# Last scaling of the second quantiser on GpSimd, query factor in the keys, one masking operation, and another merge table for two interleaved streams

## The chip, the cores and the metric

The kernel runs on one core of a Trainium2 chip. The metric is the device time of one launch in microseconds. TensorE, VectorE, ScalarE, GpSimd and SyncE (the last only issues transfers) run their own instruction queues in order and meet by semaphores.

## The reference

Four layers of cross attention and feed-forward are applied to `x` (32 batches of 64 tokens, width 128), each added to it with a gate:

```python
x = x + tanh(g_xattn[0]) * L0_xattn(layernorm(x), ctx, mask, bias)   # a0
x = x + tanh(g_ffn[0])   * L0_ffn(layernorm(x))      # f0: 8 experts choose their top 16 tokens
x = x + tanh(g_xattn[1]) * L1_xattn(layernorm(x), ctx)  # a1: 16 heads of 64, causal
x = x + tanh(g_ffn[1])   * L1_ffn(layernorm(x))      # f1: int8 product
x = x + tanh(g_xattn[2]) * L2_xattn(layernorm(x), ctx, mask2)  # a2: relu squared, normalised
x = x + tanh(g_ffn[2])   * L2_ffn(layernorm(x))      # f2: 31 experts, top 3, and a shared one
x = x + tanh(g_xattn[3]) * L3_xattn(layernorm(x), ctx)  # a3: 16 heads of 8, softmax
x = x + tanh(g_ffn[3])   * L3_ffn(layernorm(x))      # f3: gate, up and down with 4-bit quantisation
```

What the change touches is in a0 and f3:

```python
q = _nan_clamp(q); k = _nan_clamp(k); v = _nan_clamp(v)
logits = einsum('bhqd,bhkd->bhqk', q, k) / sqrt(8) + bias
logits = where(mask == 0, -10000.0, logits)
...
def fake_quant_nvfp4(x, global_scale):      # f3, twice: on x and on the hidden layer
    amax = max(abs(xb), axis=-1)            # blocks of 16
    sc8 = clip(amax / 6 * global_scale, 0, 448).astype(float8_e4m3fn)
    dq = sc8 / global_scale
    a = clip(abs(xb) / safe_dq, 0, 6)
    return sign(xb) * nearest_e2m1(a) * dq  # this last product is "the last scaling"
```

## The kernel before

The 2048 tokens are cut into four pieces of 512 (four tiles of 128 tokens, which are two batches each). There are two slots, 0 and 1; each has its own buffers (`e0`, `pT0`, `arena0` are slot 0's, `e1`, ... slot 1's) and four of the eight PSUM banks (0 to 3 and 4 to 7), and carries one piece through the eight stages a0, f0, a1, f1, a2, f2, a3, f3. This is done in two turns, "turn 0" and "turn 1", so a slot runs through sixteen stages. Slot 1 first prepares the quantised weights (`prep`). Slot 1 is always some stages behind slot 0.

Every engine's work for one slot is a Python generator that yields before each step; a step is a few waits and the instructions behind them. `weave` merges the two slots' generators, per engine, by a string of zeros and ones (`ORDER`): each character says whose next step is issued. The engines are in order, so this table alone sets which slot's instruction stands in front of which. It cannot change the order within a slot.

The stages differ in what they ask for. a1 and f2 are heavy on TensorE. In f2 each of 32 experts takes an up product (L1773), a product that spreads its gates (L1779) and a down product (L1784), with a Gelu on ScalarE (L749) and one multiplication on VectorE (L1341) between. In a0, a2 and a3 scores (L1515, L1741) go through VectorE, GpSimd and ScalarE and are transposed (L1469) for the values (L1477). f3 is mostly VectorE's: `quantise` is a chain of sixteen operations, each waiting for the one before, once on 512 elements a partition (the normed `x`) and twice on 1024 (the hidden layer, two tiles each time). Its steps for the hidden layer:

- `hid` (L1398): up product times Silu of the gate product, two tiles.
- `quantise` (L927 to L972): maximum of each block, its scale in nine small operations, then seven over the whole tile: by the reciprocal, clipping, exponent, rounding.
- `scaled` (L977): the rounded values in `qa` times the block scales, row 1 of `qsm`, into `hq` in bf16. TensorE waits for it, transposes the two tiles (L1863), ScalarE copies them out (L797), and the down products (L1849) follow.

`qa`, `qsm` and `hq` are single: for the second pair of tiles VectorE waits, before it quantises, until `h1` is full, which says that the first pair has been transposed. On TensorE the last gate and up products (`gate_up(3)`) stand behind those transposes.

In a0 `clamp` bounds the projected query in three pieces into `qc`, a predicated copy puts back what the clamp would have altered, and L1066 multiplies by 8 to the power -0.5 into `qs`. ScalarE writes four copies of the clamped keys, each masked to one head of four (`kx`, by `hmask`, a column of ones and zeros). Per tile the bias is added, then L1091 writes -10000 where the mask says so, once for each of the tile's two batches, and the row maximum follows (L1097); GpSimd subtracts it (L498).

GpSimd's other work: the inverse root in each norm (L472 to L487, tiny), the division by the sum in a1 (L506), the mask in a2 (L515), and the weight transfers.

## Time and profile before

| | us |
|---|---|
| median of 3 runs | 1169.2 |
| lowest, highest | 1161.24, 1172.23 |
| the profiled execution, device time | 1165.38 |
| its span, first to last instruction | 1163.4 |
| busy: TensorE, VectorE, ScalarE, GpSimd | 918.7, 655.9, 473.2, 191.7 |

Mean granted TensorE clock 0.846. Busy times are of one engine; what an engine waits for is read from the timeline and the waits. A stretch of the span can be matched to stages by the lines that run in it. From the timeline: slot 1's f1 of turn 1 ends at about 877 us, slot 0's last f2 at about 933, slot 1's last f2 at 1054, slot 1's last a3 at 1109, slot 0's last f3 at 1121.

### The profile page before, as it was taken

Reading aid. Unit: us, or ns where it says so; the run is one execution under the profiler, and the core shown is the slowest. Engines: PE = TensorE matmul, PEld = TensorE weight load, DVE = VectorE, ACT = ScalarE, POOL = GpSimd, SP = SyncE. Lnnn points to the kernel's source line nnn. Section 1 sums busy time; section 2 is a strip of 40 time slices with the busy share of each in tenths; the row PEclk is TensorE's granted clock in tenths of the full one; section 3 lists DMA queues with packets and bytes.
Section 4 is the critical chain, followed back from the end, with each engine's and each line's share of the span. In section 5 each row is a group of like instructions: output and inputs, shape, how many; then the busy total and the mean of one; then the engine's idle time right before and its main releaser. Section 6 shows DMA issues by size and latency. Waiting matters only on the chain.

```text
span 1163.4 us, 17557 instructions
## 1 busy us (share of the span) xinstructions
PE 918.7 (79%) x6936; PEld 622.4 (53%) x6943; DVE 655.9 (56%) x1662; ACT 473.2 (41%) x738; POOL 191.7 (16%) x281
## 2 busy tenths in 40 slices
PE   2176889888889989996875779888889988996821
PEld 1164767766744465344563667766754465543611
DVE  4777653352353365748876695353354345337776
ACT  2031635445343453644422354445443545434411
POOL 3611221123210120001120122023210120001010
PEclk9976798989889988997665799998899957997655
DMA  6600000000000000000000000000000000000000
GB/s 203 244 10 1 10 2 2 1 2 3 1 2 0 1 10 1 1 1 19 1 1 0 10 1 2 1 2 1 1 1 1 1 1 1 1 1 1 1 9 9
DMA packets 10450, 16.25 MB, mean 14 GB/s; under 512 B 2849, under 2 KB 7778, under 8 KB 9858
## 3 DMA queue, kind: packets, MB, share of 16 engines
q0 software_dynamic: 2224, 10.04, 2.4%
q1 hardware_dynamic: 8146, 5.11, 1.7%
q8 instruction: 55, 0.90, 0.3%
q14 instruction: 25, 0.20, 0.1%
HBM read 14.09 MB, written 1.05 MB: 13 GB/s over the span
## 4 chain that ended last, share of the span: by engine, by line
PE 32%; DVE 14%; ACT 5%; POOL 4%; issue 2%; POOLq 0%; DVEq 0%; ACTq 0%
PE bank L1784 6%; PE bank L1773 5%; PE bank L1477 4%; PE bank L1501 2%; PE bank L1642 2%; PE bank L1779 1%; POOL rstd L475 1%; PE bank L1469 1%; PE bank L1515 1%; PE bank L1585 1%; DVE xn L864 1%; DVE stats L855 1%; DVE x L871 1%; PE bank L1685 1%; ACT pT L588 1%
## 5 line engine op out<-in xcount | busy, mean ns | idle before, releaser
L1341 DVE TENSOR_TENSOR pT<-bank,e 128x512 f32<-128x512 f32 x128 | 88.3, 690 | 126.4 <-PE bank L1779 119.3
L749 ACT ACTIVATE e<-bank,bu 128x512 f32<-128x512 f32 x128 | 87.3, 687 | 139.0 <-PE bank L1773 138.9
L1773 PE MATMUL bank<-xnT,wu 128*128 128x512 f32 x256 | 134.9, 611 | 1.0 <-ACT e L749 1.0
L1477 PE MATMUL bank<-vals,pT 128*128 128x36 f32 x768 | 117.1, 317 | 20.8 <-ACT pT L588 16.8
L1477 PEld LDWEIGHTS bank<-vals,pT 128*128 128x128 f32 x768 | 114.4, 235 | 33.5 <-ACT pT L588 18.4
L1784 PE MATMUL bank<-pT,wd 128*128 128x512 f32 x256 | 131.5, 594 | 0.3 <-DVE pT L1341 0.3
L472 POOL TENSOR_SCALAR ve<-mv 128x4 f32<-128x4 f32 x32 | 8.6, 268 | 534.7 <-DVE mv L859 534.1
L1469 PE MATMUL bank<-ident,e 128*128 128x128 f32 x384 | 66.1, 321 | 38.5 <-ACT e L614 24.0
L668 ACT ACTIVATE arena<-bank 128x512 f32<-128x512 f32 x96 | 56.8, 597 | 87.9 <-PE bank L1642 49.6
L588 ACT ACTIVATE pT<-bank 128x512 f32<-128x512 f32 x104 | 58.5, 596 | 62.5 <-PE bank L1469 61.4
L1469 PEld LDWEIGHTS bank<-ident,e 128*128 128x128 f32 x384 | 52.2, 166 | 57.0 <-ACT e L614 29.2
L1773 PEld LDWEIGHTS bank<-xnT,wu 128*128 128x128 f32 x256 | 48.9, 194 | 59.2 <-issue 56.6
L1784 PEld LDWEIGHTS bank<-pT,wd 128*128 128x128 f32 x256 | 48.4, 191 | 38.1 <-issue 33.1
L1515 PE MATMUL bank<-arena 32*64 32x256 f32 x512 | 52.2, 540 | 18.2 <-issue 10.0
L614 ACT ACTIVATE e<-e 128x1024 f32<-128x1024 f32 x32 | 33.8, 1056 | 75.4 <-POOL e L498 61.5
L515 POOL TENSOR_TENSOR e<-e,mask 128x1024 f32<-128x1024 f32 x16 | 37.8, 2362 | 159.6 <-ACT e L735 159.6
L588 ACT ACTIVATE arena<-bank 128x512 f32<-128x512 f32 x56 | 31.3, 597 | 51.6 <-PE bank L1669 21.0
L864 DVE TENSOR_SCALAR xn<-x,mv,rstd 128x128 f32<-128x128 f32 x128 | 35.6, 342 | 29.7 <-POOL rstd L487 29.4
L1779 PE MATMUL bank<-arena,sel 96*128 96x512 bf16 x128 | 49.4, 386 | 1.6 <-DVE pT L1341 1.5
L498 POOL TENSOR_TENSOR e<-e,tops 128x1024 f32<-128x1024 f32 x16 | 30.7, 1922 | 117.7 <-DVE tops L1097 106.7
L588 ACT ACTIVATE xnT<-bank 128x512 f32<-128x512 f32 x36 | 21.4, 596 | 67.4 <-PE bank L1442 41.8
L1442 PE MATMUL bank<-ident,xn 128*128 128x128 f32 x96 | 21.9, 333 | 31.5 <-DVE xn L864 31.5
(300 smaller groups left out, 1702.0 us busy)
## 6 DMA issues: line engine op xcount, KB each, us to landing
wu<-in_wu POOLq DMA_DIRECT2D x1, 1984.0 KB, 8.1
wd<-in_wd POOLq DMA_DIRECT2D x1, 1984.0 KB, 12.3
ctxT<-in_ctxT SPq DMA_DIRECT2D x4, 256.0 KB, 3.2
x<-in_x SPq DMA_DIRECT2D x4, 256.0 KB, 4.8
mask<-in_mask SPq DMA_DIRECT2D x8, 128.0 KB, 3.5
w1f<-in_w1f POOLq DMA_DIRECT2D x1, 1024.0 KB, 6.8
w2f<-in_w2f POOLq DMA_DIRECT2D x1, 1024.0 KB, 8.7
out<-x SPq DMA_DIRECT2D x4, 256.0 KB, 2.3
```

Source lines behind the costliest of these rows:

```text
L515: g.tensor_tensor(u.e[:, t % 3, :].rearrange("p (h q) -> p h q", h=H), u.e[:, t % 3, :].rearrange("p (h q) -> p h q", h=H), u.mask2[:, t, ...
L588: act.activation(dst, c.bank(use)[:, :] if src is None else src, ACT.Copy).then_inc(c.takes(use), 1)
L668: act.activation(dst, c.bank(use)[:, :], ACT.Copy, scale=0.125 if what == "q" else 1.0).then_inc(c.takes(use), 1)
L749: act.activation(u.hb[:, e % 4, :], c.bank(f"up{e}")[:, :], ACT.Gelu, bias=bu2[:, e:e + 1]).then_inc(c.takes(f"up{e}"), 1)
L864: v.tensor_scalar(u.xn[:, t, :], x[:, t, :], u.mv[:, t, 0:1], u.rstd[:, 0, t:t + 1], ALU.subtract, ALU.mult).then_inc(c.sem("xn"), 1)
L1341: v.tensor_tensor(u.hg[:, e % 4, :], c.bank(use)[:, :], u.hb[:, e % 4, :], ALU.mult).then_inc(c.takes(use), 1)
L1469: i = turn(c.bank(use)[:, 128 * hh:128 * hh + 128], u.e[:, t % 3, at:at + 128], ident[:, :])
L1477: i = mm(c.bank(use)[:, 36 * hh:36 * hh + 36], u.pT[:, t % 2, 128 * hh:128 * hh + 128], u.vals[:, t, hh, :, :].rearrange("p b c -> p (b c) ...
L1515: last[i4 % 2] = mm(c.bank(f"s{t}{'ab'[i4 % 2]}")[64 * p:64 * p + 64, 256 * b:256 * b + 256], u.qs[rows, col:col + 64], u.kx[rows, :, col: ...
L1773: mm(c.bank(use)[:, :], wu2[:, e, :], u.xnT[:, :], start=True, stop=True).then_inc(c.fills(use), 1)
L1779: mm(c.bank(use)[:, :], sel[:, e:e + 1].to_broadcast([96, 128]), u.g3T[0:96, :], start=True, stop=True).then_inc(c.fills(use), 1)
L1784: mm(c.bank("acc")[:, :], wd2[:, e, :], u.hg[:, e % 4, :], start=e == 0, stop=False).then_inc(c.sem("down"), 1)
```

## The change

Four things are changed.

1. The last scaling of the hidden layer's quantiser moves from VectorE to GpSimd, in a new generator `f3` there. VectorE signals `rounded` instead. `qa` and `qsm` get second buffers, so the wait for `h1` moves from VectorE, ahead of the quantiser, to GpSimd, ahead of the second scaling. The first quantiser (of `x`) keeps its scaling on VectorE.
2. The factor of the query goes into the columns with which ScalarE masks the keys (`hm8` is `hmask` times 8 to the power -0.5); the query's clamp writes `qs` directly, and the multiplication and its wait are gone.
3. The two batches of a tile are masked by one predicated copy over 1024 elements.
4. The four strings of `ORDER` are others, for all engines.

```diff
-            u.qsm = sb(f"qsm{s}", [128, 5, 64])
+            u.qsm = sb(f"qsm{s}", [128, 2, 5, 64])
...
-            u.qa = part(pT, 0, 1024)
+            u.qa = (part(pT, 0, 1024), part(e, 2048, 1024))
...
+            def f3(u, c):
+                yield from roots(u, c)
+                for P in range(2):
+                    yield
+                    pool.wait_ge(*c.due("rounded", P + 1))
+                    if P == 1:
+                        pool.wait_ge(*c.full("h1"))
+                    g.tensor_tensor(u.hq.rearrange("p r (n c) -> p (r n) c", c=16), u.qa[P].rearrange("p (n c) -> p n c", c=16),
+                                    u.qsm[:, P, 1, 0:64].unsqueeze(2).to_broadcast([128, 64, 16]), ALU.mult).then_inc(c.sem("hq"), 1)
...
-                act.wait_ge(S0["const_in"], 16 * 8)
+                act.wait_ge(S0["consts"], 1)
                 act.wait_ge(*c.due("k_clamped", 1))
                 for j in range(4):
-                    i = act.activation(u.kx[:, j, :], u.kc[0], ACT.Copy, scale=hmask[:, j:j + 1])
+                    i = act.activation(u.kx[:, j, :], u.kc[0], ACT.Copy, scale=hm8[:, j:j + 1])
...
-                yield from clamp(u, u.qr, u.qc, 9.6)
-                d(v.copy_predicated(u.qc[0], u.qc[2].bitcast(I32), u.qr))
-                yield
-                d.wait()
-                v.tensor_scalar(u.qs, u.qc[0], RS8, None, ALU.mult).then_inc(c.sem("qs"), 1)
+                yield from clamp(u, u.qr, (u.qs, u.qc[1], u.qc[2]), 9.6)
+                v.copy_predicated(u.qs, u.qc[2].bitcast(I32), u.qr).then_inc(c.sem("qs"), 1)
...
-                    for b in range(2):
-                        d(v.copy_predicated(of_batch(e, b), u.mask0[:, t, b, :].unsqueeze(1).to_broadcast([128, 8, S]),
-                                            neg[:, 0:1].unsqueeze(2).to_broadcast([128, 8, S])))
+                    d(v.copy_predicated(e.rearrange("p (h n) -> p h n", n=2 * S),
+                                        u.mask0[:, t, :, :].rearrange("p b k -> p (b k)").unsqueeze(1).to_broadcast([128, 8, 2 * S]),
+                                        neg[:, 0:1].unsqueeze(2).to_broadcast([128, 8, 2 * S])))
...
-                    if P == 1:
-                        dve.wait_ge(*c.full("h1"))
-                    yield from quantise(u, u.hid.rearrange("p r n -> p (r n)"), 64, gs[:, 1:2], rgs[:, 1:2],
-                                        u.qa, u.qp, None, at, 0.6)
-                    scaled(u, u.qa, 64, u.hq.rearrange("p r n -> p (r n)")).then_inc(c.sem("hq"), 1)
+                    yield from quantise(u, u.hid.rearrange("p r n -> p (r n)"), 64, gs[:, 1:2], rgs[:, 1:2], u.qa[P], u.qp, P)
+                    dve.sem_inc(c.sem("rounded"), 1)
```

The table itself (its PE string had 1448 characters and has 1448 now, ACT's 886 and 886, DVE's 1197 and 1193, GpSimd's 267 and 275):

```diff
     "pool":
-        "1111000000011111111111111111111110000111111000000111100000011111100011111100000001100000001000100000011111111111"
...
+        "1111000000011111111111111111111110000111111000000111111111100000000111111011010000000000001001111110011111100100"
```

**TensorE, turn 0, at slot 0's f1.** Lines in the changed kernel are up to ten higher. Before, the f1 product of slot 0 (L1727) is followed by slot 1's first a1 tiles (`arena1`, `w1`) and the projections of slot 0's a2 (`w2`):

```order
L1727 MATMUL bank1<-qrhs,arena0 128x128 x4
L1642 MATMUL bank6<-ctxT1,w1 128x128 x4
L1642 MATMUL bank7<-ctxT1,w1 128x128 x4
L1450 MATMUL bank2<-ctxT0,w2 128x512
L1454 MATMUL bank3<-w2,ctxT0 128x128 x4
L1642 MATMUL bank6<-xnT1,w1 128x128 x4
L1642 MATMUL bank7<-xnT1,w1 128x128 x4
L1651 MATMUL bank4<-causal_bf,ident_bf 128x512
```

After it, two `wo1` products of slot 1 (L1689, bank6), the ends of its first two a1 tiles, stand ahead of slot 0's f1 product (L1731); the second of them closely:

```order
L1659 MATMUL bank5<-arena1 64x64 x16
L1689 MATMUL bank6<-wo1,arena1 128x128 x8
L1724 MATMUL bank0<-ident_bf,arena0 128x128 x4
L1641 MATMUL bank6<-w1,ctxT1 128x512
L1731 MATMUL bank1<-qrhs,arena0 128x128 x4
L1454 MATMUL bank2<-ctxT0,w2 128x512
L1458 MATMUL bank3<-w2,ctxT0 128x128 x4
```

and slot 1's f1 product (L1731) and its a2 stand before slot 0's a2 has ended:

```order
L1731 MATMUL bank5<-qrhs,arena1 128x128 x4
L1454 MATMUL bank6<-ctxT1,w2 128x512
L1458 MATMUL bank7<-w2,ctxT1 128x128 x4
L1481 MATMUL bank3<-vals0,pT0 128x36 x16
L1446 MATMUL bank4<-ident,xn1 128x128 x4
L1489 MATMUL bank2<-ident,arena0 128x128 x4
L1464 MATMUL bank6<-xnT1,w2 128x512
L1505 MATMUL bank0<-wo,xnT0 64x128 x16
```

Moved: slot 1's first `wo1` product stood behind slot 0's f1 product, and now two of the four stand ahead of it; a2 of slot 1 begins beside a2 of slot 0 and not beside the experts of its f2.

**TensorE, turn 1, the end of slot 1's f2.** Before, at slot 1's last experts, slot 0's a3 is at its output product (L1493, L1501), and its f3 is next:

```order
L1773 MATMUL bank7<-xnT1,wu2 128x512
L1779 MATMUL bank5<-arena1,sel 128x512
L1784 MATMUL bank6<-pT1,wd2 128x512
L1493 MATMUL bank1<-bo,ones 128x512
L1501 MATMUL bank1<-wo,xnT0 64x128 x16
L1779 MATMUL bank5<-arena1,sel 128x512
L1784 MATMUL bank6<-pT1,wd2 128x512 x2
L1809 MATMUL bank6<-arena1,bd2 128x512
L1814 MATMUL bank4<-ident,arena1 128x128 x4
```

Now slot 0's a3 is at its first scores there (L1519), with all transposes and values to come:

```order
L1777 MATMUL bank7<-xnT1,wu2 128x512
L1783 MATMUL bank5<-arena1,sel 128x512
L1788 MATMUL bank6<-pT1,wd2 128x512
L1519 MATMUL bank0<-arena0 64x256 x2
L1519 MATMUL bank1<-arena0 64x256 x2
L1519 MATMUL bank0<-arena0 64x256 x2
L1519 MATMUL bank1<-arena0 64x256 x2
L1783 MATMUL bank5<-arena1,sel 128x512
L1788 MATMUL bank6<-pT1,wd2 128x512 x2
L1813 MATMUL bank6<-arena1,bd2 128x512
```

Moved: slot 0's a3 except its projections, from beside slot 1's expert loop to behind it, beside slot 1's a3.

**VectorE, the end of turn 1.** Before, slot 1's two hidden quantisers are alone (`qsm1`, `pT1` only, from its first L1398 on):

```order
L972 TENSOR_TENSOR pT1<-pT1 128x1024
L977 TENSOR_TENSOR arena1<-pT1,qsm1 128x1024
L1398 SCALAR_TENSOR_TENSOR e1<-bank5,cgu,e1 128x512 x2
L927 TENSOR_REDUCE qsm1<-e1 128x64
L930 TENSOR_SCALAR qsm1<-qsm1,gs 128x64
```

Now the two slots' alternate:

```order
L976 TENSOR_SCALAR pT0<-pT0 128x1024
L937 TENSOR_REDUCE qsm1<-e1 128x64
L979 SCALAR_TENSOR_TENSOR pT0<-pT0 128x1024
L940 TENSOR_SCALAR qsm1<-qsm1,gs 128x64
L982 TENSOR_TENSOR pT0<-pT0 128x1024
L943 TENSOR_SCALAR qsm1<-qsm1 128x64
L1405 SCALAR_TENSOR_TENSOR e0<-bank1,cgu,e0 128x512
L946 TENSOR_SCALAR qsm1<-qsm1 128x64
L949 TENSOR_SCALAR qsm1<-qsm1 128x64
L952 TENSOR_TENSOR qsm1<-qsm1 128x64
```

and GpSimd's last four operations are the scalings, in turn:

```order
L508 TENSOR_TENSOR arena0<-pT0,qsm0 128x1024
L508 TENSOR_TENSOR arena1<-pT1,qsm1 128x1024
L508 TENSOR_TENSOR arena0<-e0,qsm0 128x1024
L508 TENSOR_TENSOR arena1<-e1,qsm1 128x1024
```

Moved: slot 0's f3, from beside slot 1's a3 to beside slot 1's f3.

## Rows read from the trace of the kernel before

**Rows 1.** The page: span, busy shares, TensorE and its granted clock in forty slices, chain.

```profile
span 1163.4 us, 17557 instructions
PE 918.7 (79%) x6936; PEld 622.4 (53%) x6943; DVE 655.9 (56%) x1662; ACT 473.2 (41%) x738; POOL 191.7 (16%) x281
...
PE   2176889888889989996875779888889988996821
...
PEclk9976798989889988997665799998899957997655
...
PE 32%; DVE 14%; ACT 5%; POOL 4%; issue 2%; POOLq 0%; DVEq 0%; ACTq 0%
```

**Rows 2.** Busy us by stretch: window, length, PE, PEld, DVE, ACT, POOL, granted clock, DMA.

```profile
217.00:259.00 42.00, 33.19 (x481) 27.93 (x480) 20.37 (x56) 20.11 (x33) 9.89 (x15) 0.88 0.01 2
259.00:312.00 53.00, 46.47 (x614) 39.03 (x616) 14.72 (x37) 28.71 (x54) 15.30 (x12) 0.90 0.01 2
870.00:922.00 52.00, 52.00 (x165) 23.71 (x163) 22.68 (x51) 25.06 (x41) 4.41 (x7) 1.00 0.00 1
922.00:962.00 40.00, 34.09 (x216) 22.93 (x215) 16.53 (x54) 16.86 (x29) 11.16 (x15) 0.66 0.00 0
962.00:1053.30 91.30, 88.33 (x345) 46.88 (x346) 39.32 (x94) 37.59 (x52) 1.41 (x3) 0.93 0.00 1
1053.30:1108.00 54.70, 39.86 (x242) 27.41 (x242) 42.56 (x100) 24.67 (x32) 3.33 (x10) 0.69 0.00 1
1108.00:1163.40 55.40, 11.01 (x59) 5.62 (x60) 40.05 (x76) 6.93 (x11) 3.49 (x6) 0.53 0.03 10
```

**Rows 3.** Timeline (start, duration), TensorE, two gate products of slot 0's f2 that follow each other.

```profile
351.12 0.38 PE L1779 MATMUL bank<-arena,sel 96*128 96x512 bf16 x1
...
353.06 0.38 PE L1779 MATMUL bank<-arena,sel 96*128 96x512 bf16 x1
```

**Rows 4.** Groups on VectorE by shape: count, busy us, mean ns, idle before.

```profile
L1091 DVE COPY_PREDICATED_SCALAR e<-mask,neg 128x512 f32 x32 | 23.2, 777 | 0.3
...
L1368 DVE TENSOR_REDUCE tops<-bank 128x8 f32<-128x512 f32 x32 | 20.6, 683 | 12.2 <-PE bank L1515 12.0
...
L1097 DVE TENSOR_REDUCE tops<-e 128x16 f32<-128x1024 f32 x16 | 19.3, 1207 | 0.2
```

**Rows 5.** Groups on GpSimd: the division in a1.

```profile
L506 POOL TENSOR_TENSOR e<-e,sums 128x1024 f32<-128x1024 f32 x16 | 30.5, 1909 | 79.8 <-DVE sums L1216 79.8
```

**Rows 6.** Timeline, GpSimd and VectorE at 602 us.

```profile
601.56 2.27 POOL L498 TENSOR_TENSOR e<-e,tops 128x1024 f32<-128x1024 f32 x1 [5.75 <-DVE tops L1097]
602.10 2.01 DVE L960 TENSOR_SCALAR pT<-pT 128x512 f32<-128x512 f32 x1
...
604.14 0.43 DVE L963 TENSOR_SCALAR pT<-pT 128x512 int32<-128x512 int32 x1
```

**Rows 7.** The page's groups: values, transposes and scores on TensorE.

```profile
L1477 PE MATMUL bank<-vals,pT 128*128 128x36 f32 x768 | 117.1, 317 | 20.8 <-ACT pT L588 16.8
...
L1469 PE MATMUL bank<-ident,e 128*128 128x128 f32 x384 | 66.1, 321 | 38.5 <-ACT e L614 24.0
...
L1515 PE MATMUL bank<-arena 32*64 32x256 f32 x512 | 52.2, 540 | 18.2 <-issue 10.0
```

**Rows 8.** Timeline, VectorE, slot 1's last a3 residual to the last residual.

```profile
1107.90 0.75 DVE L871 SCALAR_TENSOR_TENSOR x<-bank,tg,x 128x512 f32<-128x512 f32 x1 [1.67 <-PE bank L1501]
...
1117.10 0.68 DVE L927 TENSOR_REDUCE qsm<-xn 128x32 f32<-128x512 f32 x1
...
1124.17 0.69 DVE L977 TENSOR_TENSOR arena<-pT,qsm 128x512 bf16<-128x512 f32 x1
...
1129.97 1.22 DVE L927 TENSOR_REDUCE qsm<-e 128x64 f32<-128x1024 f32 x1
...
1139.81 1.22 DVE L977 TENSOR_TENSOR arena<-pT,qsm 128x1024 bf16<-128x1024 f32 x1
...
1155.31 1.22 DVE L977 TENSOR_TENSOR arena<-pT,qsm 128x1024 bf16<-128x1024 f32 x1
...
1159.89 0.75 DVE L871 SCALAR_TENSOR_TENSOR x<-bank,cgu,x 128x512 f32<-128x512 f32 x1 [3.37 <-PE bank L1849]
```

More of the change, by code:

```diff
@@ L914, in values_apart, with quantise @@
                                       ).then_inc(c.sem("v_ready"), 1)
-            def quantise(u, src, nb, gs_col, rgs_col, a, p, dst, at, step):
+            def quantise(u, src, nb, gs_col, rgs_col, a, p, q):
                 d = u.d
@@ L925, in spread @@
                     return of.unsqueeze(2).to_broadcast([128, nb, 16])
-                am, sc, p2, dq, z = [u.qsm[:, i, 0:nb] for i in range(5)]
+                am, sc, p2, dq, z = [u.qsm[:, q, i, 0:nb] for i in range(5)]
                 d(v.tensor_reduce(am, blocks(src), AX, ALU.max, apply_absolute_value=True))
```

82 lines of the change are left out of this document (41 added, 41 removed), and 2 rows, old and new, of the table COUNTS.

## The prediction

> **What bounds the kernel now.** I read the page first [rows 1]: TensorE is busy 79% of 1163.4 us, VectorE 56%, and the chain that ended last puts only 32% on TensorE. So no engine is the bound throughout. The forty slices show where TensorE idles: the first two (weights and first activations arrive) and the last three. In between it stands at 7 to 9 tenths. The granted clock is not level: 9 tenths in most slices, 5 or 6 where TensorE had been idle before.
>
> Then the busy time by stretch [rows 2]. From 870 to 922 us slot 0 runs the expert loop of its f2 and TensorE is busy 52.0 of 52 us at clock 1.00. The same from 962 to 1053 us, slot 1's f2: 88.3 of 91.3. In such a stretch the time is TensorE's, and one expert takes 1.94 us [rows 3], from one gate product to the next. From 1053 on, slot 1's a3 beside slot 0's f3, it is busy 39.9 of 54.7 us at 0.69, and in the last 55.4 us, which are nearly all slot 1's f3, 11.0. Those last two stretches hold 59 of the 245 us in which TensorE does nothing. Their bound is VectorE's chain: 42.6 and 40.1 us busy.
>
> So the order decides twice: which stage of one slot lies beside an expert loop (it is hidden there), and what is left when both loops are over.
>
> **The parts of the edit, one by one.**
> *Mask.* Two predicated copies of 777 ns become one over 1024 elements. What twice the length costs is read from two reductions: 683 ns for 512, 1207 ns for 1024 [rows 4], so 524 more for the added half. I take 777 + 524 = 1.30 us, saving 0.25 us, four times in each of four a0 stages. Bounds: 1.21 us (as the reduction) and 1.55 us (no gain).
> *Query factor.* One VectorE scaling of 128x512, 0.43 us by one of that shape [rows 6], and the link behind it leave each a0; ScalarE's four masked copies read another column and cost the same. Together an a0 is 4 x 0.25 + 0.45 = 1.4 us shorter. Of four a0 stages I count two as setting the pace (the first, beside the weight preparation, and slot 0's second, beside VectorE-heavy stages): **-3 us**, bounds 0 and -6.
> *Scaling on GpSimd.* VectorE loses 1.22 us, eight times [rows 8]. GpSimd has no row with this shape; its nearest is the multiplication of 128x1024 by a factor spread over the innermost axis, 1.91 us [rows 5]. The longest such row stood at 2.27 [rows 6]. I take 1.91, since such rows differ only in how far the factor is spread. The Trainium skill (GPSIMD Engine Reference, section Engine selection) advises against the step: elementwise work on a tile belongs on VectorE, GpSimd being about half as fast with two inputs. By its ratio of 1.96 the scaling would take 2.4 us, and the kernel some 2 us more than my sum; this case's rows stand nearer to 1.6 times. With about 0.1 us for the added hand-over, each half of an f3 gets 0.8 us longer for whoever waits on it. The early wait for `h1` is no gain: the second half's last input stands on TensorE behind the transposes that fill `h1`, so it is always over by then.
>
> There is a cost that the edit's text does not show. At 602.10 a VectorE scaling of 128x512 lasts 2.01 us; its like two rows on lasts 0.43. It began after a GpSimd operation of 128x1024 (601.56 for 2.27 us) and ended 0.28 us behind it [rows 6]; the trace has seven more like it. So a VectorE operation that goes from SBUF to SBUF is **held until GpSimd's is over**: about 1.6 us. The quantiser is made of such operations, and when both slots are in f3 it is the other one's chain that is held. The price lies between 0 (nothing of the kind comes due) and 1.9 a scaling; I take the row's 1.6.
>
> The Trainium skill (GPSIMD Engine Reference, section Key points) has GpSimd share its SBUF interfaces with VectorE, in contention with instructions in a two-port mode or with two SBUF inputs; the row agrees for a scaling with one input.
>
> In the first turn there are four scalings: I count two where VectorE sets the pace, each -1.2 + 0.8 + 1.6: **+2 us**, bounds -3 (no hold) and +8 (all four on the path).
>
> **The order, first turn.** Slot 1 now runs closer behind slot 0: two of its four a1 tiles have gone through `wo1` when slot 0's f1 product is issued, where before none had. For that, two a1, and then two a2, stand side by side, and less of slot 1's a2 is left to lie beside slot 0's f2. Before, a2 of slot 0 beside a1 of slot 1 (259 to 312 us) kept TensorE busy 46.5 of 53 us, and a1 beside a1 and f1 (217 to 259) 33.2 of 42 [rows 2]. In exchange slot 0's a3 lies wholly beside slot 1's f2, a pair like 962 to 1053 us with hardly an idle microsecond. I find some 10 us more idle in the first and 8 us less in the second: **+2 us**, bounds -15 and +20. This is the least certain term. Between (second turn to f2) the two orders pair the same stages: 0.
>
> **The order, last stretch.** Both orders reach slot 1's f1 of turn 1 with the same work done, about 870 us in the trace before. From there to 1053.3 TensorE was busy 52.0 + 34.1 + 88.3 = 174.4 us. Now slot 0's a3 leaves most of itself until slot 1's experts are done: the transposes (66.1 us over twelve stages, 5.5 each), the values (117.1 over twelve, 9.8) and three of four tiles' scores (52.2 over eight, three quarters of 6.5) [rows 7], 20 us. That makes 154 us, and I allow 2 for idle where before it was 9, since f2's routing in slot 1 now lies beside slot 0's experts. The stretch 922 to 962 ran at clock 0.66; kept busy, its 34.1 us would take 22.5 at full clock. I take half of this, 6 us. End of slot 1's f2: 870 + 154 + 2 - 6 = 1020.
> Then slot 1's a3, 54.6 us alone with an f3 (1053.3 to 1107.9), now with the rest of slot 0's a3. TensorE's part is 39.9 - 4 (f3's) + 20 = 56 us at clock 0.69, less at a higher one. I take 57: 1077.
> Then both f3 together, bound by VectorE. From slot 1's residual on, the rows of the order give: rest of slot 0's first quantiser 3.4; norm of slot 1 2.4; its first quantiser 7.8 (1117.10 to 1124.86); four second quantisers of 9.8 each without their scaling (1129.97 to 1139.81) 39.3; eight products of 0.75 (as a residual), 6.0; one residual 0.8 [rows 8]. Sum 59.7. Added: three holds of 1.6 (4.8), the last scaling on GpSimd 1.9, from there to the end of the residual 4.1 (as 1156.53 to 1160.64 before), output 2.8, and 1 for stalls: 74.3. End 1077 + 74.3 = 1151.3 against 1163.4: **-12 us**, bounds -28 (clock full throughout, no holds) and +6 (next part).
>
> **Sum.** -3 + 2 + 2 - 12 = -11: span 1152.4, and with the 2.0 us that lie around the span (1165.4 - 1163.4) 1154.4 for an execution like this. The three runs have their median 3.8 us above this execution; I add about half: **1156 us**.
>
> **Rivals.**
> *More is won (1140).* The clock stays at its upper level through the tail: all 11.6 us of the 922 to 962 stretch come back, and the pair of a3 takes 50 us instead of 57, and the first turn is worth nothing either way. 1156 - 6 - 7 - 2, about 1140. For it: 1.00 in every stretch where TensorE had no gap [rows 2]. Against: a3 waits on exponentials, 0.66 and 0.69 in the stretches with an a3.
> *The tail gives nothing (1167).* The two a3 go at the pace of the present a3 (39.9 busy of 54.7, so 56/0.73 = 77 us less the clock's share, some 64), and each hold costs twice, since GpSimd's operation is delayed by VectorE as well (2.27 against 1.91). 1156 + 7 + 4 = 1167. For it: two equal chains ask for the same engine at the same time.
> *Slower (1185).* Place: first turn, a1 beside a1, then a2 beside a2. A stage pair of one kind cannot fill TensorE. By the order the two a1 lie beside each other for about twice the 42 us of 217 to 259 (an estimate). If the busy share there is that stretch's 0.79 and not the 0.88 of its neighbour, which my sum assumes, 84 us of it cost 10 more. Slot 0's a2, with half of another a2 in place of half an a1 beside it, idles 8 more (twice the 6.5 of 259 to 312, and a little). And in the last turn the same happens to the two a3: +11, as in the case above. 1156 + 29 = 1185. It decides if the pair of a1 falls under a busy share of 0.8. The whole gain, half of which is an order that a few waits can upset, is then lost.
> *The edit does nothing* (the scalings wait on GpSimd behind another slot's work): slot 1's two scalings of turn 0 stand behind slot 0's f0 moments. But the VectorE order puts those moments before that quantiser ends, so this costs nothing; I fold it into the cases above.
>
> **Chances.** Forecast (1146 to 1167) 0.42; more is won 0.22; tail gives nothing 0.20; slower 0.16. The range 1134 to 1184 leaves out the far half of the first and of the last rival, and the bounds beyond. A measurement of this kernel tells about 1% from no change: 1157.5 and 1181. Under 1157.5 lie the 1140 case and somewhat over half of the forecast: 0.48. Above 1181 lies most of the last rival: 0.14. The rest 0.38.
>
> **What the profile after would show.** Merged predicated copies of about 1.30 us; GpSimd scalings of 1.9 to 2.3 us; VectorE scalings of up to 2 us beside them. Slot 1's last expert at about 1020 us, the residual of its a3 at about 1077, and some 75 us from there. I am wrong if slot 1's f2 ends later than 1035 (first turn or a loop that isn't full), if the pair of a3 takes over 65 us, or if VectorE idles over 10 us in the last 75.

## The result and the profile after

| | before | changed | forecast |
|---|---|---|---|
| median of the runs, us | 1167.2 (4 runs) | 1118.9 (4 runs) | 1156 |
| lowest, highest | 1161.2, 1172.2 | 1117.3, 1121.8 | 1134, 1184 |
| ratio of the two, 95% interval | | 0.959 (0.954 to 0.964) | 0.989 |
| span of the profiled execution | 1163.4 | 1116.1 | 1152.4 |

The kernel is 4.1% faster, and 15 us under the low end of the range. From the page of the changed kernel, the lines that answer to [rows 1]:

```profile
span 1116.1 us, 17543 instructions
...
PE 891.6 (80%) x6938; PEld 603.4 (54%) x6943; DVE 650.5 (58%) x1634; ACT 468.8 (42%) x735; POOL 205.7 (18%) x289
...
PE   2167889998679999995886489988879999999522
...
PEclk8556599999768999997855599999899999999555
```

The instructions of TensorE are the same, yet it is busy 27.1 us less (918.7 to 891.6), so they ran faster; and it is idle 20.2 us less (244.7 to 224.5). The mean granted clock tells nothing of this: 0.846 before, 0.838 now. The forty digits do. Slices 30 to 37 now stand at 9, where before the 33rd, 34th and 37th fell to 5, 7 and 7; in exchange the start shows 8556, which cost little (another execution of this kernel, told of below, has 9996 there and a span of 1116.5 us).

Where the stages end says where the 47.3 us came from (VectorE's last instruction of a stage, us):

| | before | changed | step, and what was forecast for it |
|---|---|---|---|
| slot 1's f3 of turn 0 ends | 662.1 | 650.0 | -12.1, forecast about +2 |
| slot 1's f1 of turn 1 ends | 877.4 | 860.6 | 215.3 to 210.6: -4.7, forecast about -1 |
| slot 1's last f2 ends | 1054.3 | 998.7 | 176.9 to 138.1: -38.8, forecast 142.6 |
| slot 1's last a3 ends | 1108.6 | 1047.5 | 54.3 to 48.8: -5.5, forecast 57 |
| span ends | 1163.4 | 1116.1 | 54.8 to 68.6: +13.8, forecast 74.3 |

(1020 in the forecast was counted from 870, which is 7.4 us ahead of the end of slot 1's f1, so 142.6 from there.) The forecast had the last three right in sign and order, 18.4 us too long in all, and it had the first two at nothing: 18 us more.

Busy time by stretch in the changed kernel, with the columns of [rows 2]. First slot 0's a3 of turn 0 beside slot 1's experts, and slot 0's a1 of turn 1; then the last stretch: slot 0's f2 beside slot 1's a2, slot 1's f2 and the start of slot 0's a3, the pair of a3, the pair of f3:

```profile
425.50:472.00 46.50, 46.39 (x278) 27.39 (x277) 26.36 (x60) 31.77 (x40) 2.06 (x6) 1.00 0.02 7
655.90:748.80 92.90, 83.50 (x1050) 68.67 (x1049) 56.58 (x129) 44.52 (x72) 19.97 (x20) 0.96 0.01 2
860.60:906.60 46.00, 45.07 (x246) 23.48 (x245) 16.46 (x45) 24.66 (x44) 11.48 (x10) 0.96 0.00 1
906.60:998.70 92.10, 91.31 (x303) 42.86 (x302) 46.02 (x110) 40.70 (x59) 4.13 (x12) 1.00 0.00 0
998.70:1047.50 48.80, 42.89 (x361) 33.65 (x360) 32.97 (x91) 19.90 (x30) 4.13 (x12) 0.84 0.01 1
1047.50:1116.10 68.60, 17.63 (x87) 8.24 (x88) 57.06 (x109) 12.75 (x19) 10.62 (x10) 0.50 0.03 8
```

The same stages before:

```profile
405.00:457.00 52.00, 46.43 (x356) 33.99 (x355) 30.69 (x100) 24.97 (x39) 8.97 (x14) 0.80 0.02 6
664.00:764.60 100.60, 86.14 (x1098) 70.38 (x1098) 61.27 (x150) 47.28 (x77) 21.71 (x26) 1.00 0.01 2
877.40:1054.30 176.90, 168.02 (x702) 90.59 (x701) 73.74 (x184) 76.37 (x117) 17.63 (x28) 0.88 0.00 1
1054.30:1108.60 54.30, 38.86 (x238) 26.89 (x239) 42.39 (x100) 24.67 (x32) 2.69 (x6) 0.69 0.00 1
```

From 860.6 to 998.7 TensorE is idle 1.7 us of 138.1. Before, slot 0's a3 lay in this stretch, and 8.9 us of it were idle, at a mean clock of 0.88. Taken out, it fits into the pair of a3, which at 48.8 us is no longer than slot 1's a3 had been beside an f3 (54.3).

### The profile page after: what moved, and what is told of

Read it like the earlier page. It is cut to its first block, busy times and chain, and to the rows that moved or that the text cites. A ratio compares the mean times of both kernels' runs of the same rounds, so it can differ in the third digit from the quotient of the medians.

```text
span 1116.1 us, 17543 instructions
## 1 busy us (share of the span) xinstructions
PE 891.6 (80%) x6938; PEld 603.4 (54%) x6943; DVE 650.5 (58%) x1634; ACT 468.8 (42%) x735; POOL 205.7 (18%) x289
## 4 chain that ended last, share of the span: by engine, by line
PE 55%; DVE 20%; ACT 9%; issue 8%; POOL 6%; SPq 1%; DMA 1%; POOLq 0%; DVEq 0%; ACTq 0%
PE bank L1777 9%; PE bank L1788 9%; PE bank L1481 7%; PE bank L1505 3%; PE bank L1646 3%; PE bank L1783 2%; PE bank L1473 2%; PE bank L1659 2%; PE bank L1689 2%; ACT pT L598 2%; POOL rstd L475 2%; DVE xn L874 2%; PE bank L1589 2%; PE bank L1641 2%; PE bank L1519 1%
## 5 line engine op out<-in xcount | busy, mean ns | idle before, releaser
L1481 PEld LDWEIGHTS bank<-vals,pT 128*128 128x128 f32 x768 | 109.7, 227 | 38.3 <-issue 20.2
L1481 PE MATMUL bank<-vals,pT 128*128 128x36 f32 x768 | 112.4, 310 | 22.4 <-ACT pT L598 15.0
L874 DVE TENSOR_SCALAR xn<-x,mv,rstd 128x128 f32<-128x128 f32 x128 | 40.9, 383 | 48.5 <-POOL rstd L487 48.3
L1519 PE MATMUL bank<-arena 32*64 32x256 f32 x512 | 47.1, 496 | 23.0 <-issue 9.4
L598 ACT ACTIVATE arena<-bank 128x512 f32<-128x512 f32 x56 | 31.3, 596 | 59.7 <-PE bank L1673 25.7
L516 POOL TENSOR_TENSOR e<-e,sums 128x1024 f32<-128x1024 f32 x16 | 30.4, 1904 | 136.8 <-DVE sums L1223 136.8
```

The source lines that it names most:

```text
L598: act.activation(dst, c.bank(use)[:, :] if src is None else src, ACT.Copy).then_inc(c.takes(use), 1)
L874: v.tensor_scalar(u.xn[:, t, :], x[:, t, :], u.mv[:, t, 0:1], u.rstd[:, 0, t:t + 1], ALU.subtract, ALU.mult).then_inc(c.sem("xn"), 1)
L1481: i = mm(c.bank(use)[:, 36 * hh:36 * hh + 36], u.pT[:, t % 2, 128 * hh:128 * hh + 128], u.vals[:, t, hh, :, :].rearrange("p b c -> p (b c) ...
L1519: last[i4 % 2] = mm(c.bank(f"s{t}{'ab'[i4 % 2]}")[64 * p:64 * p + 64, 256 * b:256 * b + 256], u.qs[rows, col:col + 64], u.kx[rows, :, col: ...
```

## Experiments

Most kernels differ only in the table. "The old table" is that of before, fitted to the edited code (no step for the query's scaling, a step for each scaling on GpSimd). Where a kernel changes table, the new one is followed up to a step, and the steps that are left go in the order of the old one, or the other way round. In words, not in code:

```diff
-ORDER = new
+ORDER = new[until slot 1 has ended stage X] + old[the steps not yet taken]
```

### The edits or the table, the first or the last part

**edits_old_order**: the edited code, `ORDER = old`.

> The three edits (GpSimd scaling, query factor, one mask operation) under the merge table of before; GpSimd's scalings are put at the places where VectorE's stood in time. Theory A, the table makes the gain: 1160 to 1170 us, the a0 edits give about 3 and the scaling costs about 3, mostly in slot 1's lone f3 at the end, which gets 1.6 us longer. Rival B, the edits make the gain by shorter VectorE chains and the table only follows them: 1140 or less.

**order_only**: the code of before, `ORDER = new`.

> The kernel before under the new merge table, with none of the edits. Theory A: 1118 to 1126 us, within 7 of the changed kernel. Rival B: 1145 or more. If the table needs the scaling on GpSimd in the last stretch (two f3 side by side, bound by VectorE), the loss shows there: the stretch from slot 1's last a3 to the end gets longer than its 68.6 us by up to 5.

**tail_new**: old until slot 1's f1 of turn 1, then new. **tail_old**: the reverse.

> The changed kernel with the old table up to slot 1's f1 of turn 1 and the new one from there. If the two parts of the table's gain are independent (30 us of span in the last stretch, 17 before it): about 1136 us. If the first part's gain is lost later because the slots meet at the same place anyway: about 1120. As I had forecast it (12 in the tail): 1153.

> The changed kernel with the new table up to slot 1's f1 of turn 1 and the old one from there. Independent parts: about 1149 us (17 us under before). As I had forecast the first turn (no gain): 1165 or more.

| kernel | median us (range) | ratio to before (95%) |
|---|---|---|
| edits_old_order | 1167.6 (1163.8 to 1167.9) | 0.9985 (0.9974 to 0.9996) |
| order_only | 1124.1 (1119.5 to 1126.8) | 0.961 (0.958 to 0.964) |
| tail_new | 1141.9 (1131.8 to 1145.2) | 0.976 (0.971 to 0.981) |
| tail_old | 1149.1 (1144.9 to 1153.8) | 0.984 (0.980 to 0.987) |

The edits alone are worth 0.15%; the table makes the gain. order_only and the changed kernel (0.959, 0.954 to 0.964) can't be told apart. 0.976 times 0.984 is 0.960: the two parts add up, and the last stretch is the larger. tail_new came out 6 us over the 1136 expected for independent parts (in its trace the pair of a3 took 53.7 us against 48.8, a difference that the last section takes up), tail_old where it was expected. The cut itself costs little here: slot 1 ends this f1 100.0 us behind slot 0 before, and 98.1 in the changed kernel.

### The last stretch: moving a3, or pairing f3

**f3_paired_only**: new until slot 1's f1 of turn 1, old until slot 1's last f2 ends (a3 of slot 0 beside the experts, as before), then new.

> Edited code; the new table up to slot 1's f1 of turn 1, then the old one until slot 1's last f2 ends (so slot 0's a3 lies beside slot 1's experts, as before), then slot 1's a3 alone and after it both f3 side by side, as in the new one. With the old order all the way from there the kernel took 1149, with the new one 1119. My theory: the 30 us come from leaving slot 0's a3 for a pair with slot 1's a3 (the expert loop ends 38 us sooner and the clock stays at 1.00), which pairing the two f3 alone doesn't give: slot 1's a3 stands alone for about 45 us, the f3 pair takes 69, so about 1150 or slower. Rival: the gain is that of two f3 side by side, each filling the other's waits (VectorE 57 of 68.6 us busy); then some two thirds of the 30 us are here, 1128 or less.

**f3_serial**: new until both last a3 are done, then slot 0's f3, then slot 1's.

> The changed kernel with the last two stages one after the other: the new table until the last a3 of both slots are done, then the whole f3 of slot 0, then that of slot 1. In the changed kernel the pair took 68.6 us. One f3 alone took about 52 us before (1108.6 to 1160.6). My theory: the pair is a gain of 35 us (twice 52 against 68.6) once a3 is over for both slots: about 1152, and TensorE's clock stands at its lower level all the time. Rival: f3 is bound by VectorE, 57 of 68.6 us busy, so in series it takes hardly more than 57 and its waits, 80: 1130.

1154.9 (ratio 0.989, 0.986 to 0.992) and 1141.5 (0.978, 0.975 to 0.982). Beside them stand tail_old with 1149.1, which has neither step, and the changed kernel with 1118.9, which has both. Pairing f3 alone makes the kernel 6 us *slower*, moving a3 alone makes it 8 faster, both together 30. The stretches say why. f3_paired_only, slot 1's last a3 almost alone, and the pair of f3:

```profile
1034.50:1084.10 49.60, 37.66 (x214) 26.51 (x212) 22.77 (x63) 15.36 (x21) 4.43 (x12) 0.61 0.00 1
1084.10:1152.40 68.30, 17.63 (x87) 8.24 (x88) 57.12 (x110) 12.75 (x19) 10.62 (x10) 0.52 0.03 8
```

f3_serial, slot 0's f3 (the part behind the a3 pair) and slot 1's:

```profile
1045.30:1086.70 41.40, 8.79 (x43) 4.17 (x44) 25.63 (x44) 7.02 (x10) 3.86 (x2) 0.50 0.00 0
1086.70:1139.00 52.30, 8.94 (x43) 4.16 (x44) 31.28 (x66) 5.73 (x9) 5.92 (x8) 0.50 0.03 10
```

One a3 takes 49.6 us at clock 0.61, two together 48.8 at 0.84: the second costs nothing. What is left of both f3 takes 93.7 in series and 68.6 side by side, 16 more than one of them (52.3). An f3 beside an a3 is nearly hidden as well (52.5 us in tail_old for slot 1's a3 with slot 0's f3, against 49.6), so pairing the f3 gains only if something else has taken its place beside a3, and that is slot 0's a3. Of f3_serial my theory asked for 1152 and the rival for 1130; 93.7 us for the two lies between (I had counted slot 0's f3 whole, though 11 us of it lie in the pair of a3, in both kernels).

### The first part

Three kernels change table inside turn 0, **new_to_a1**, **new_to_a2** and **new_to_f2** (new until slot 1 has ended that stage, then old), one the other way, **new_from_f2** (old until slot 0 has ended its f2, then new).

> Edited code; the new table until slot 1 has ended its a1 of turn 0 (two a1 side by side), then the old table. Old order throughout: 1167.6; new order up to slot 1's f1 of turn 1, then old: 1149. At that point the same work was done at 269.4 us against 280.7, but the pair of a2 that follows in the new order gives these 11 us back. My theory: the first turn's gain lies where slot 0's a3 stands beside slot 1's f2 at full clock, which the old table doesn't have; so 1160 to 1168 here. Rival: the two a1 side by side are the gain (11 us), and only the pair of a2 loses it: 1155 to 1158 here, as good as or better than the whole first turn.

> Edited code; the new table until slot 1 has ended its a2 of turn 0 (both pairs, a1 and a2, are there), then the old one, in which slot 0's f2 and the first half of its a3 go ahead of most of slot 1's f2. The kernel with the new table up to the end of slot 1's f2 took 1162.3, that up to the end of slot 1's a1 1179.6. My theory: without a3 beside the experts the first turn has no gain: 1163 to 1175. Rival: the gain of the first turn is made by the end of the a2 pair: 1162 or less.

> Edited code; the new table until slot 1 has ended its f2 of turn 0, with slot 0's a3 beside it, then the old one. Old order throughout: 1167.6; new order up to slot 1's f1 of turn 1, then old: 1149. My theory: the first turn's gain of 16 us is there once slot 0's a3 has gone beside slot 1's f2: 1148 to 1154. Rival: it comes later, in the second turn's a0 to f1, where the slots stand a little differently: 1160 or more here.

> Edited code; the old table until slot 0 has ended its f2 of turn 0 (a1 and a2 of slot 1 as before, no pair of a1), then the new one: slot 1 first goes on by itself to the place it has in the new order, some way into its f2, and slot 0's a3 then lies beside that expert loop. With the old order until slot 1's f1 of turn 1, and then the new one, the kernel took 1142; with the new order throughout, 1119. My theory: the 17 to 20 us of the first turn come from where slot 0's a3 lies (beside experts, clock 1.00, instead of beside the end of slot 1's a2 at 0.80), so most of them are here: 1122 to 1130. Rival: they come from the slots standing closer from the start (a1 beside a1, a2 beside a2), which this kernel doesn't have: 1138 or more.

| table | median us (range) | ratio to before (95%) |
|---|---|---|
| new to a1 | 1179.6 (1178.7 to 1181.1) | 1.009 (1.008 to 1.011) |
| new to a2 | 1173.0 (1170.7 to 1181.7) | 1.006 (1.002 to 1.011) |
| new to f2 | 1162.3 (1161.1 to 1165.6) | 0.995 (0.993 to 0.997) |
| new from f2 | 1145.1 (1139.0 to 1150.9) | 0.981 (0.976 to 0.986) |

Of the four, one lies where my theory put it (a2), two where the rival did (to f2, from f2) and one outside both (a1). The last takes my theory down as it stood: with slot 0's a3 beside the experts, the kernel is no faster than tail_new (1141.9). The traces show why such cuts can't settle it. The two orders hold the slots at different distances: slot 1 ends f1 39 us behind slot 0 in the new one and 74 in the old one. A cut forces one slot to stand until the distance is that of the other table. In new_to_a1 slot 1 does nothing from 295.4 to 331.0; in new_from_f2 slot 0 does nothing from 405.5 to 450.9, while slot 1's a2 and the start of its f2 run alone. The busy time in these holes, first new_to_a1, then new_from_f2 (slot 1's a2, the start of its f2, and then slot 0's a3 beside it):

```profile
295.40:331.00 35.60, 20.07 (x135) 17.52 (x135) 7.14 (x31) 7.84 (x15) 9.12 (x9) 0.57 0.00 0
```

```profile
405.50:431.60 26.10, 17.31 (x116) 14.85 (x100) 3.78 (x14) 5.85 (x11) 4.70 (x2) 0.50 0.00 1
431.60:450.90 19.30, 10.91 (x30) 5.76 (x31) 8.44 (x43) 6.60 (x9) 2.07 (x6) 0.59 0.00 0
450.90:500.50 49.60, 49.49 (x283) 28.90 (x282) 26.34 (x60) 32.42 (x41) 2.06 (x6) 0.98 0.02 6
```

Alone, an a2 keeps TensorE busy two thirds of the time, and what it does then runs at clock 0.50. The a3 beside the experts is as good in new_from_f2 as in the changed kernel (49.5 busy of 49.6 at 0.98), but it only came there through 45 us of which 28 were busy, at clock 0.50 and 0.59.

At the end of turn 0 the distances agree (115 us before, 108 now), so a cut there costs little. **turn0_new_rest_old** and **turn0_old_rest_new**:

> Edited code; the new table until slot 1 has ended its f3 of turn 0, then the old one. The slots' distance there is nearly the same in both orders (108 and 115 us), so little is lost by the change of table. Old order throughout: 1167.6; new until slot 1's f1 of turn 1: 1149. My theory: the first part's gain is made in turn 0 (same work at 541 us for 557) and the old order of the second turn keeps it: 1148 to 1155. Rival: the second turn's a0 to f1 also needs the new order (the kernel with the new table up to slot 1's f2 came to 1162 only): 1159 or more.

> Edited code; the old table until slot 1 has ended its f3 of turn 0, then the new one. With the old order up to slot 1's f1 of turn 1, and then the new one, 1142; with the new order throughout, 1119. My theory: the second turn up to f1 gives nothing of its own: 1137 to 1144. Rival: a part of the first 17 us is made there: 1132 or less.

1154.7 (1151.4 to 1157.0; ratio 0.987, 0.984 to 0.991) and 1131.7 (1130.8 to 1134.3; 0.968, 0.965 to 0.972). The new turn 0 is worth 12.9 us against edits_old_order, and 12.7 as the step from 1131.7 to the changed kernel (some 11 by the ratios to before, 0.968 and 0.959): my theory on it holds. But turn0_old_rest_new is 10 us faster than tail_new, so the rival holds too: the second turn up to f1 has a gain of its own. In the two traces it is 6.4 us at the end of slot 1's f1 (875.5 against 881.9) and 4.7 at the end of its f2; the other 6.4 of the 11.1 us between the traces come from the clock in the pair of a3 (47.3 and 53.7 us for the same products, see the last section). The gain is in slot 0's a1, which from its first step takes 100.0 to 102.4 us with the old order there (before, edits_old_order, tail_new, turn0_new_rest_old) and 92.9 to 93.7 with the new one (changed, tail_old, turn0_old_rest_new). tail_new, and turn0_old_rest_new:

```profile
668.40:770.80 102.40, 89.02 (x1099) 72.64 (x1098) 60.67 (x145) 47.33 (x77) 21.75 (x26) 0.97 0.01 2
```

```profile
671.70:765.40 93.70, 84.65 (x1050) 69.25 (x1049) 56.57 (x129) 44.54 (x72) 19.98 (x20) 0.95 0.01 2
```

5% fewer products are done in it (slot 0's own are the same), and TensorE idles 9.1 us instead of 13.4. Of the 8.7 us between the two rows 2.0 are spent ahead of that first step, which stands further back in the new order: from the end of slot 0's f0 the stage takes 95.7 us against 102.4. That leaves 6.7.

### The edits under the new table

**scaling_dve**: the scaling back on VectorE, with the second buffers and the table kept.

```diff
-                    dve.sem_inc(c.sem("rounded"), 1)
+                    if P == 1:
+                        dve.wait_ge(*c.full("h1"))
+                    scaled(u, u.qa[P], 64, u.hq.rearrange("p r n -> p (r n)"), P).then_inc(c.sem("hq"), 1)
```

> The changed kernel with one part undone: the last scaling of the hidden layer's quantiser is on VectorE again (the second buffers and the table stay, the wait for h1 stands right before the scaling). My theory: the scaling on GpSimd is worth nothing by itself; per half of an f3 it costs the chain 0.8 us and holds now and then (four of eight scalings held a VectorE operation), and gives VectorE 1.22 us, which in the last stretch is somebody's wait. In the tail four scalings: on VectorE each is 0.8 shorter for its own chain but takes 1.22 from the other slot's. Expected 1116 to 1122, no difference from the changed kernel (1119) over 0.3%. Rival: when both f3 lie side by side VectorE is the bound (57 of 68.6 us busy), and four scalings of 1.22 put back make the tail 5 us longer, the kernel 1124 or more. Second rival: the holds (1.6 each) are what the pair loses, and without them it is 5 us faster, 1114.

**a0_undone**: the masks in two operations and the query's factor by itself, as in the diff of the change with its signs exchanged.

> The changed kernel without its two edits in a0: masks of two operations, and the query's factor as an operation of its own. With the old table the edits together were worth 1 to 2 us. My theory: nothing to be measured, 1118 to 1122 (3 us by my sum, half of what the measurement tells). Rival: under the new table, where two VectorE-heavy stages meet in a0, they decide more: 1125 or above.

1123.6 (1119.8 to 1130.0) and 1124.2 (1119.8 to 1129.1), each between what my theory and the rival asked for. Both are 5 us over the changed kernel, but they were not compared with it on one chip. a0_undone has a span of 1117.8 us in its profile, 1.7 over the changed one's, and the ranges overlap: that edit can't be told from nothing. For the scaling I took three kernels on one chip: the changed one again, **scaling_split** (on GpSimd only in turn 0), and the first once more:

```diff
+                    if c.turn == 0:
+                        dve.sem_inc(c.sem("rounded"), 1)
+                    else:
+                        ...
+                        scaled(u, u.qa[P], 64, u.hq.rearrange("p r n -> p (r n)"), P).then_inc(c.sem("hq"), 1)
```

> The changed kernel itself, for a comparison on the same chip: 1117 to 1122, with a pair of a3 of 48.8, 53.7 or 56.6 us by the clock that is granted in it (0.84, 0.78, 0.73).

> The changed kernel with the last scaling on GpSimd in turn 0 and on VectorE in turn 1. My theory: in the last pair of f3 the scaling on GpSimd costs 2 us (68.6 against 66.6 us), since it is longer, needs a hand-over and holds VectorE, and the clock of the pair of a3 has nothing to do with it: about 2 us under the changed kernel, 1115 to 1120. Rival: the longer time with the scaling on VectorE (1123.6) is its own, through VectorE's load: 1121 or more.

> The changed kernel with the last scaling on VectorE in both turns, as run before at 1123.6 (1119.8 to 1130.0). My theory: no difference from the changed kernel over 2 us on the same chip, the runs differing by the clock in the pair of a3. Rival: in turn 0 the scaling on GpSimd is a gain of 3 us or more, since VectorE's time counts there: 1121 or more, and over the kernel with the split.

| kernel | median us (range) | ratio to before (95%) |
|---|---|---|
| changed_again | 1120.3 (1118.8 to 1124.6) | 0.959 (0.957 to 0.960) |
| scaling_split | 1118.2 (1116.4 to 1121.3) | 0.957 (0.955 to 0.958) |
| scaling_dve_5 | 1125.7 (1119.5 to 1131.7) | 0.963 (0.960 to 0.966) |

The traces separate two effects. Stretch by stretch from slot 1's f1 on (its a2; the pair of a3; the pair of f3), scaling_split:

```profile
866.00:912.10 46.10, 45.17 (x246) 23.47 (x245) 16.54 (x46) 24.71 (x44) 11.47 (x10) 0.96 0.00 1
...
1004.10:1052.50 48.40, 42.54 (x361) 33.43 (x360) 32.96 (x92) 19.94 (x30) 4.12 (x12) 0.86 0.01 1
1052.50:1119.10 66.60, 17.63 (x87) 8.24 (x88) 57.66 (x114) 12.75 (x19) 2.89 (x6) 0.52 0.03 8
```

and scaling_dve_5:

```profile
862.60:907.00 44.40, 43.47 (x246) 23.14 (x245) 16.52 (x45) 24.65 (x44) 11.47 (x10) 1.00 0.00 1
...
999.00:1055.70 56.70, 50.83 (x361) 39.65 (x360) 32.96 (x92) 20.04 (x30) 4.12 (x12) 0.73 0.00 1
1055.70:1122.30 66.60, 17.65 (x87) 8.25 (x88) 57.65 (x114) 12.75 (x19) 2.89 (x6) 0.52 0.03 8
```

First, the pair of f3 takes 66.6 us in all four kernels with the scaling on VectorE there, and 68.3 to 68.6 in those with GpSimd: the step costs 1.7 to 2.0 us in the last stretch, as my theory had it. Second, the pair of a3 has the same instructions and the same 5.9 us idle in each, and lasts 48 or 57 us by the clock alone. That is where the 5 us between the traces of scaling_dve_5 and changed_again are (56.7 against 48.3). So neither expectation holds as it stood: the difference is over the 2 us of my theory, and the rival's reason is wrong, since the scaling in turn 0 is not worth 3 us by VectorE's time (from slot 1's f2 to its f3, turn 0 takes 134.5 us in scaling_dve_5 and 137.6 in changed_again, so it is shorter with the scaling on VectorE). The a3 pair has no scaling in it, and tail_new, with all of them on GpSimd, has 53.7 us; why the clock fell deeper in these executions is not settled. All three kernels with the scaling on VectorE in turn 0 (order_only, scaling_dve, scaling_dve_5) have the long pair of a3, against two of the eight without, so it isn't excluded that the edit matters by shifting when later gaps fall. scaling_split, at 1118.2, is the fastest median of all; but from the changed kernel on the same chip it is not told apart (intervals of 0.9552 to 0.9578 and 0.9571 to 0.9602 overlap).

## Why the prediction was wrong

**What bounds the kernel**: right. Expert loops are TensorE's, the end is VectorE's, and the order decides what lies beside what.

**The parts of the edit**: right in size, and right that they decide nothing. The groups after (count, busy us, mean ns), merged masks, row maxima, and the two forms of the scaling:

```profile
L1097 DVE COPY_PREDICATED_SCALAR e<-mask,neg 128x1024 f32 x16 | 21.6, 1353 | 0.3
L1104 DVE TENSOR_REDUCE tops<-e 128x16 f32<-128x1024 f32 x16 | 19.4, 1213 | 0.2
...
L508 POOL TENSOR_TENSOR arena<-pT,qsm 128x1024 bf16<-128x1024 f32 x4 | 7.8, 1954 | 64.9 <-DVEq L1411 64.9
L508 POOL TENSOR_TENSOR arena<-e,qsm 128x1024 bf16<-128x1024 f32 x4 | 7.7, 1932 | 55.5 <-DVEq L1411 55.5
```

1.35 us for the merged copy, against 1.30; 1.94 for the scaling, against 1.91. By the Trainium skill's ratio of 1.96 (GPSIMD Engine Reference, section Elementwise — side-by-side cycle accounting) an estimate would have been 2.4; the nearest row of the same engine was the better source. The advice of that page's section Engine selection in the Trainium skill, to keep such work on VectorE, agrees with the last stretch (1.7 to 2.0 us lost). All edits together: forecast -3 and +2 in the first part, measured -1.5 over the whole kernel (edits_old_order, 0.9985).

**The hold** was real. GpSimd, then VectorE, in the pair of f3:

```profile
1072.98 1.93 POOL L508 TENSOR_TENSOR arena<-pT,qsm 128x1024 bf16<-128x1024 f32 x1 [20.40 <-DVEq L1411]
```

```profile
1073.06 0.75 DVE L1405 SCALAR_TENSOR_TENSOR e<-bank,cgu,e 128x512 f32<-128x512 f32 x1
1073.73 1.24 DVE L946 TENSOR_SCALAR qsm<-qsm 128x64 int32<-128x64 int32 x1
1075.00 0.20 DVE L949 TENSOR_SCALAR qsm<-qsm 128x64 f32<-128x64 f32 x1
```

The product that reads a bank (0.75 us) goes on during the scaling; the 128x64 step behind it, 0.20 by its like, ends at 1074.97 with the scaling at 1074.91. Three such holds lie in the pair (1.0, 1.0 and 1.7 us, 3.8 together); I had set three of 1.6, 4.8. The Trainium skill (SBUF — State Buffer, section SBUF: two separate sides) calls what the two engines share an exclusive lock that is held for the whole instruction, and taken by VectorE's operations in a two-port mode or with two SBUF inputs. These rows agree: the held step ends with the scaling, however short it is, and the one that reads PSUM is not held. My sentence in the prediction, that any operation from SBUF to SBUF is held, was too wide. A reduction in slot 1's a1, from SBUF, took its usual 1.21 us beside GpSimd's mask in slot 0's a2 and ended first:

```profile
781.46 1.21 DVE L1220 TENSOR_REDUCE sums<-e 128x16 f32<-128x1024 f32 x1
```

```profile
781.40 2.37 POOL L525 TENSOR_TENSOR e<-e,mask 128x1024 f32<-128x1024 f32 x1 [3.48 <-ACT e L745]
```

**The order, first turn: +2, measured -12.1.** This step failed. I balanced "some 10 us more idle" where stages of one kind stand side by side against 8 us less idle at a3, and put nothing for the clock. The whole turn, to the end of slot 1's f3, before and after:

```profile
0.00:662.10 662.10, 516.45 (x3797) 355.25 (x3801) 383.92 (x987) 262.33 (x406) 118.85 (x177) 0.84 0.07 23
```

```profile
0.00:650.00 650.00, 508.80 (x3789) 349.08 (x3794) 382.35 (x968) 266.42 (x408) 125.58 (x181) 0.81 0.07 23
```

The products are the same in every group but one (eight transposes fewer in the second trace). Of the 12.1 us, 4.5 are less idle time (145.7 and 141.2) and 7.6 are less busy time for the same products. So the loss that I had set against a3 did not come, and the larger part of the gain was in a term that my sum did not have.

Where the loss was to be: TensorE's work over the first 331 us, before, parted where about 2000 products are done:

```profile
0.00:280.70 280.70, 194.79 (x1988) 154.94 (x1989) 157.59 (x422) 106.60 (x170) 72.16 (x106) 0.87 0.15 49
280.70:331.00 50.30, 40.96 (x451) 33.06 (x450) 21.62 (x88) 20.54 (x35) 11.23 (x16) 0.84 0.00 1
```

and after, with the 66 us in which both slots are in a1 as a row of its own, and the last part once more in pieces: slot 0's a2 beside slot 1's f1, both a2 side by side, and slot 1's a2 with the start of slot 0's f2:

```profile
0.00:269.40 269.40, 194.99 (x2036) 155.45 (x2037) 155.34 (x398) 94.06 (x150) 64.78 (x98) 0.80 0.16 51
...
193.00:259.00 66.00, 61.49 (x978) 50.82 (x980) 23.64 (x47) 32.90 (x57) 13.49 (x12) 1.00 0.01 2
...
269.40:331.60 62.20, 42.31 (x427) 31.64 (x424) 26.98 (x91) 31.30 (x61) 21.93 (x30) 0.76 0.01 2
...
293.30:312.50 19.20, 12.62 (x89) 9.93 (x90) 13.13 (x35) 7.76 (x16) 9.22 (x9) 0.64 0.00 0
312.50:325.00 12.50, 10.09 (x72) 7.97 (x71) 5.26 (x24) 5.59 (x11) 2.07 (x6) 0.73 0.02 4
325.00:331.60 6.60, 1.40 (x33) 0.55 (x33) 1.78 (x11) 3.10 (x7) 4.33 (x7) 0.79 0.00 0
```

With about the same products done (1988 and 2036) TensorE has idled 85.9 us before and 74.4 after; in the next 451 and 427 products it is 9.3 and 19.9. The busy share in the pair of a1 is 0.93 at clock 1.00, where I had assumed 0.88 and the slower rival 0.79: that pair was no loss. What it won was given back behind it, but hardly by a2 beside a2, as I had feared. The two a2 stand side by side for 12.5 us only and leave 2.4 idle; 6.6 are idle where slot 0's a2 has slot 1's f1 beside it, and 5.2 in the few microseconds behind.

Where the gain was to be, at a3, there was more than idle time. Before, slot 0's a3 ran at clock 0.80 (405 to 457), now at 1.00 (425.5 to 472), and took 46.5 us instead of 52.0. Of the same groups, two forms with a duration each,

```profile
L1493 PE MATMUL bank<-bo,ones 1*128 1x512 f32 x2 | 2.1, 1136 | 0.0
L1460 PE MATMUL bank<-xnT,w 128*128 128x512 f32 x2 | 2.1, 1131 | 0.0
```

```profile
L1497 PE MATMUL bank<-bo,ones 1*128 1x512 f32 x2 | 1.1, 640 | 0.0
L1464 PE MATMUL bank<-xnT,w 128*128 128x512 f32 x2 | 1.0, 592 | 0.0
```

take little over half the time. That the turn as a whole is worth 11 to 13 us was shown (turn0_new_rest_old, turn0_old_rest_new). How much of the 7.6 us of busy time is slot 0's a3, and how much other stages that changed their neighbour, is not shown: it is read from the two traces that a3 has a part in it, and the run that should have shown it alone (new_from_f2) didn't.

**Between, costed at 0: -4.7 in the traces, 6 and 10 in the runs.** "Pair the same stages" was true, and not enough: within the same pair the finer order left TensorE 4.3 us less idle beside slot 0's a1.

**The order, last stretch: -12, measured -30.5.** The mechanism was right, and each term of the sum was too long, all three on the same side. To the end of slot 1's f2 142.6 against 138.1 (the 40 us around a3 came back at full clock, not at half of the gain, and 1.7 us were idle). The pair of a3 57 against 48.8, and against 47.3 to 56.7 in the eleven kernels that have it. The pair of f3 74.3 against 68.6: from 1047.5 to the last rounding at 1106.8 VectorE took 59.3 us, where my sum has 65.5 (59.7, holds 4.8, stalls 1). I had added the quantisers at their length when alone, in which each step waits for the one before. Interleaved, the other slot's step starts before the last one has ended (48 times in these 59.3 us, 4.0 us in all):

```profile
1069.20 1.21 DVE L937 TENSOR_REDUCE qsm<-e 128x64 f32<-128x1024 f32 x1
1070.33 1.22 DVE L979 SCALAR_TENSOR_TENSOR pT<-pT 128x1024 f32<-128x1024 f32 x1
1071.47 0.25 DVE L940 TENSOR_SCALAR qsm<-qsm,gs 128x64 f32<-128x64 f32 x1
1071.63 1.22 DVE L982 TENSOR_TENSOR pT<-pT 128x1024 f32<-128x1024 f32 x1
```

VectorE idled 11.5 of the last 68.6 us, over the 10 that I had named as a sign of being wrong; but 8.5 of them lie behind the last rounding, where the sum has VectorE wait as well. The end of the chain, from GpSimd's scaling to the residual, was 4.1 us, as summed (1108.86 to 1112.98).

**The rivals.** "More is won", with 0.22, had the reason right and came nearest (1140), and even it left the first turn at nothing. The objection to it, that a3 waits on exponentials and so holds the clock down, is true of one a3 (0.61 alone) and not of an a3 beside experts (1.00) or beside another (0.84). The slower rival's place, a1 beside a1, was one where nothing was lost.

## What to carry to other kernels

With two interleaved streams, cost a pairing by the busy time *and* the clock of the stretch in which each stage will lie: a stage that leaves gaps can run its own products at nearly twice their time (1131 against 592 ns here), so moving it beside a stage that fills the gaps can win twice. Two gains that look like one (moving a3, pairing f3) can be worth -6 and 8 us apart and 30 together, so ask of each stage what then stands beside the one it leaves. And an order can't be judged by a cut in its middle unless both orders hold the streams at the same distance there.
